# Re-phasing a five-stage pipeline: software phases per step, PSUM banks per stage, gate weights spread by DMA, the softmax shift as a matmul, fp32 row halves

### What does this kernel compute?

```python
h = gated_conv(x)                                   # A: 9 taps, 128 -> 64, cosine norm, sigmoid gate
h = h + causal_attention(layernorm(h))              # B: 8 heads, no softmax: r = tril(s Q s^T) (s E^T)
h = h + moe(layernorm(h), experts=4, top=2)         # C: shared MLP + 4 experts of 64->128->64->64
h = h + window_attention(layernorm(h))              # D: windows of 64, 8 heads of 8, relative bias, softmax
n = layernorm(h)                                    # E:
gate = n @ gate_w + gate_b                          #   16 experts 64 -> 128 -> 64, the top 2 weighted
moe = sum_k softmax(top2(gate))_k * (relu(n @ w1[e_k] + b1[e_k]) @ w2[e_k] + b2[e_k])
h = h + layernorm(n + moe) * gamma + beta
```

### What was edited?

- Each step has a phase of its own: `E.gate.0+3` works on the group that is three turns ahead of the one the stage would have. Any two steps can stand side by side in a turn, each engine may have another lead, and the orders are new. The residual stream is kept in a ring of groups.
- The banks are dealt out anew: A and B share 0 and 1, D has 2 and 3, E has 4 to 6, C has bank 7 alone, so that each of C's matmul groups waits for the reading of the last.
- The weights of the experts (`w_feats`) are written to DRAM and read back to all rows by DMA (`spread`); the matmuls with `sel_c` and `sel_e` are gone. One VectorE instruction adds the bias and applies the weight to an expert's output in PSUM, where ScalarE had copied it first.
- In D the maximum is subtracted by a matmul with the identity that adds to the scores in PSUM (`shift`), where VectorE had added it; `mix` multiplies each window with its own columns, and `project` yields its result turned, with no `r_out` on TensorE.
- In D and E the products of the normed features, of 64 rows, are plain fp32 on one half of the array's rows (two experts, or q and k, on the two halves), where they were two fp32r matmuls of 128 rows, with the rest of the split in the lower rows. The split of these operands on ScalarE and GpSimd is gone.

```diff
 ORDER = {
     "pe": (
-        "B.to_features.0 B.state.0 B.query.0 B.query.1 B.query.2 D.to_features.0 B.query.3 D.window_q.0 "
-        "D.window_k.0 B.omega.0 E.to_features.0 D.window_v.0 E.gate.0 B.zed.0 E.expert_in.0 D.score.0 B.omega.1 "
...
+        "D.window_q.0+3 D.window_k.0+3 E.to_features.0+3 B.zed.1+3 D.window_v.0+3 E.gate.0+3 B.r.0+3 "
+        "E.expert_in.0+3 B.r_out.0+3 C.h2_shared.0+3 D.score.0+3 E.expert_in.1+3 E.weights.0+3 A.conv_load.0+3 "
+        "C.mlp_out.0+3 C.r_out.0+3 D.shift.0+3 A.conv.0+3 D.flip.0+3 D.score.1+3 E.expert_out.0+3 E.expert_in.2+3 "
...
+        "D.mix.1+3 E.expert_out.1+3 E.expert_in.3+3 E.expert_out.2+3 D.flip.2+3 E.expert_in.4+3 E.expert_out.3+3 "
+        "D.score.3+3 E.expert_in.5+3 C.h1_shared.0+4 D.shift.3+3 E.expert_out.4+3 E.expert_in.6+3 E.expert_out.5+3 "
...
+    "sp": (
+        "C.spread.0+10 A.load.0+11 E.store.0+9 E.spread.0+10 "
     ),
...
-def schedule(name, active):
+def schedule(name):
 
     for word in ORDER[name].split():
         s, step, k = word.split(".")
-        if "ABCDE".index(s) in active:
-            yield step, "ABCDE".index(s), int(k)
+        ahead = int(k[1:] or 0)
+        yield step, "ABCDE".index(s), int(k[0]), ahead
+
+
+TURNS = [s - ahead for name in ORDER for _, s, _, ahead in schedule(name)]
+FIRST, LAST = min(TURNS), max(TURNS)
+STEADY = LAST + 1
+RING = LAST - FIRST + 2
...
-            def iteration(it, active):
-                n = Counts(eng, it)
-                for step, s, k in schedule(name, active):
+            def iteration(it):
+                counts = {}
+                for step, s, k, ahead in schedule(name):
+                    if isinstance(it, int) and not 0 <= it + ahead - s < NG:
+                        continue
                     if step in steps:
-                        steps[step](n, it, s, k)
-
-            for t in range(STAGES):
-                iteration(t, range(0, t + 1))
-            with eng.Fori(STAGES, NG) as it:
-                iteration(it, range(STAGES))
-            for t in range(NG, NG + STAGES - 1):
-                iteration(t, range(t - NG + 1, STAGES))
+                        n = counts.setdefault(ahead, Counts(eng, it, ahead))
+                        steps[step](n, it + ahead if ahead else it, s, k)
+
+            for t in range(FIRST, STEADY):
+                iteration(t)
+            with eng.Fori(STEADY, NG + FIRST) as it:
+                iteration(it)
+            for t in range(NG + FIRST, NG + LAST):
+                iteration(t)
...
+            def spread(n, it, s, k):
+
+                sp.wait_ge(w_feats_made[s], n(s))
+                sp.dma_start(w_rows[s].ap(), w_feats[s][0:NE[s], :]).then_inc(w_kept[s], 16)
+                sp.wait_ge(w_kept[s], n(s, 16))
+                rows = w_rows[s].ap().rearrange("(j i) t -> i j t", i=2)
+                for i in range(2):
+                    sp.dma_start(w_all[s][64 * i:64 * i + 64, :].rearrange("f (j t) -> f j t", t=N),
+                                 rows[i].unsqueeze(0).to_broadcast([64, NE[s] // 2, N])).then_inc(w_spread[s], 16)
+
+            run(sp, "sp", {"load": load, "store": store, "spread": spread})
...
             def h1(n, it, s, e):
                 if e == 0:
-                    pe.wait_ge(lg_read[C_], n(C_))
-                elif e == 1:
                     pe.wait_ge(h1s_made, n(C_))
                 else:
-                    pe.wait_ge(h1_made, n(C_, 4, e - 1))
-                two_pass(bank[1 - e % 2][:, 0:N], "w1c", e * 128, feats[C_][:, :]).then_inc(h1_psum, 1)
+                    pe.wait_ge(h1_made, n(C_, 4, e))
+                two_pass(one[:, 0:N], "w1c", e * 128, feats[C_][:, :]).then_inc(h1_psum, 1)
...
             def h2(n, it, s, p):
                 if p == 0:
-                    pe.wait_ge(h1_made, n(C_, 4))
                     pe.wait_ge(w_feats_made[C_], n(C_))
                 else:
                     pe.wait_ge(relu2_made[0], n(C_))
                 for i in range(2):
-                    last = mm(bank[0][64 * i:64 * i + 64, 0:N], pl("w2c", (2 * p + i) * F, F),
+                    last = mm(one[64 * i:64 * i + 64, 0:N], pl("w2c", (2 * p + i) * F, F),
                               hid1[:, (2 * p + i) * N:(2 * p + i + 1) * N], start=True, stop=True)
-                if p == 1:
-                    pe.wait_ge(h2_made[0], n(C_))
-                mm(bank[1][:, 0:N], ex("sel_c", p * 128, 128), w_feats[C_][:, :], start=True,
-                   stop=True).then_inc(h2_psum[p], 1)
+                last.then_inc(h2_psum[p], 1)
 
             def h2_shared(n, it, s, k):
...
             def window_q(n, it, s, k):
                 pe.wait_ge(feats_made[D_], n(D_))
-                two_pass(bank[3][:, 0:N], "wq", 0, feats[D_][:, :]).then_inc(wq_psum, 1)
+                mm(bank[3][:, 0:N], pl("wq")[0:64, :], feats[D_][0:64, :], start=True, stop=True).then_inc(wq_psum, 1)
 
             def window_k(n, it, s, k):
-                two_pass(bank[2][:, 0:N], "wk", 0, feats[D_][:, :]).then_inc(wk_psum, 1)
+                mm(bank[2][:, 0:N], pl("wk")[64:128, :], feats[D_][64:128, :], start=True, stop=True).then_inc(wk_psum, 1)
 
...
-                    pe.wait_ge(s_shifted, n(D_, 4, b))
+                    pe.wait_ge(p_made, n(D_, 4, b))
                 mm(bank[2][:, :], q_bd[:, b * 128:(b + 1) * 128], k_head[:, b * 512:(b + 1) * 512], start=True, stop=False)
                 mm(bank[2][:, :], ex("query"), ex("rel"), start=False, stop=True).then_inc(s_psum, 1)
+
+            def shift(n, it, s, b):
+
+                pe.wait_ge(s_max, n(D_, 4, b + 1))
+                mm(bank[2][:, :], ex("same"), neg_max[:, :].unsqueeze(2).to_broadcast([128, NH1, WS]), start=False, skip_group_check=True,
+                   stop=True).then_inc(s_shifted, 1)
 
...
             def mix(n, it, s, b):
                 pe.wait_ge(pt_made, n(D_, 4, b + 1))
-                for at, w in ((0, None), (128, pl("ones_bd"))):
-                    for p in range(4):
-                        v = v_bd[:, (b * 4 + p) * 32:(b * 4 + p + 1) * 32] if w is None else w
-                        last = mm(bank[3][32 * p:32 * p + 32, at:at + 128], v, probs_t[:, p * 128:(p + 1) * 128],
-                                  start=True, stop=True)
+                for at, ones in ((0, False), (WS, True)):
+                    for w in range(NW):
+                        for p in range(4):
+                            v = pl("ones_bd", 16 * w, 32) if ones else v_bd[:, (b * 4 + p) * VW + 16 * w:(b * 4 + p) * VW + 16 * w + 32]
+                            last = mm(bank[3][32 * p:32 * p + 32, at:at + WS], v, probs_t[:, p * 128 + w * WS:p * 128 + (w + 1) * WS],
+                                      start=(w == 0), stop=(w == 1))
                 last.then_inc(u_psum, 1)
 
             def project(n, it, s, k):
+
                 pe.wait_ge(u_made, n(D_, 4))
-                for half_ in range(2):
-                    last = mm(bank[2][64 * half_:64 * half_ + 64, 0:2 * L], pl("wp"),
-                              mixed[:, :].rearrange("p (b q) -> p b q", b=G)[:, 2 * half_:2 * half_ + 2, tok],
-                              start=True, stop=True)
-                last.then_inc(res_psum[D_], 1)
+                for b in range(G):
+                    for w, rows in ((0, WS), (1, W1N)):
+                        last = mm(bank[2][64 * w:64 * w + rows, b * F:(b + 1) * F], mixed[:, b * WS:b * WS + rows],
+                                  pl("wp", w * F, F), start=True, stop=True)
+                last.then_inc(res_turned[D_], 1)
...
-                    two_pass(bank[4 + e % 2][:, 0:N], "w1e", e * 128, feats[E_][:, :]).then_inc(e_psum[e % 4], 1)
+                    rows = slice(64 * (e % 2), 64 * (e % 2) + 64)
+                    mm(bank[4 + e % 2][:, 0:N], pl("w1e", e * 128, 128, rows=rows), feats[E_][rows, :], start=True,
+                       stop=True).then_inc(e_psum[e % 4], 1)
...
-                mm(bank[6][:, 0:N], ex("sel_e", j * 128, 128), w_feats[E_][:, :], start=True, stop=True)
                 for i in range(2):
                     e = 2 * j + i
                     pe.wait_ge(e_relu[e % 4], n(E_, 4, e // 4 + 1))
-                    last = mm(bank[7][64 * i:64 * i + 64, 0:N], pl("w2e", e * F, F), hid_e[e % 4][:, :],
+                    last = mm(bank[6][64 * i:64 * i + 64, 0:N], pl("w2e", e * F, F), hid_e[e % 4][:, :],
                               start=True, stop=True)
...
-                fn(probs[:, :], shifted[:, :], ACT.Exp).then_inc(p_made, 1)
+                fn(probs[:, :], bank[2][:, :], ACT.Exp).then_inc(p_made, 1)
...
-            def expert_out(n, it, s, j):
-                act.wait_ge(e_out[j % 2], n(E_, 4, j // 2 + 1))
-                act.wait_ge(e_added[j % 2], n(E_, 4, max(j // 2 - 1, 0)))
-                fn(pair_out[j % 4][:, :], bank[7][:, 0:N], ACT.Identity, bias=pl("b2e", j, 1)).then_inc(e_taken[j % 2], 1)
...
             def score(n, it, s, b):
                 dve.wait_ge(s_psum, n(D_, 4, b + 1))
```

(134 more changed lines are left out.)

159 lines of the change are left out of this document (80 added, 79 removed), and 27 rows, old and new, of the table ORDER.

### What does the profiler show before the change?

How to read it: one execution, slowest core, us unless ns; L and a number is a source line. 1 busy time by engine, 2 the same in 40 slices (tenths; PEclk the granted TensorE clock), 3 DMA queues, 4 the chain that set the end, 5 groups by cost and what they waited for, 6 DMA issues and landing times. The chain is left out here.

```text
span 2524.0 us, 40011 instructions
## 1 busy us (share of the span) xinstructions
PE 2238.1 (89%) x12960; PEld 1259.6 (50%) x12960; DVE 1404.9 (56%) x3684; ACT 1313.3 (52%) x2692; POOL 727.4 (29%) x880
## 2 busy tenths in 40 slices
PE   4689999999999999999999999999999999999774
PEld 2345455455555455555545555555555554555442
DVE  2245555665556565555566565556655555656553
ACT  2235555555555555555555554555555555555442
POOL 1012333232223322232332333332332232233222
PEclk7678988998888998889899898889988888999787
DMA  2000000000000000000000000000000000000000
GB/s 81 5 5 5 7 7 6 6 0 6 6 6 6 6 6 0 6 6 6 6 6 1 5 6 6 6 6 6 0 6 6 6 6 6 3 3 3 3 3 4
DMA packets 32021, 17.04 MB, mean 7 GB/s; under 512 B 15600, under 2 KB 31600, under 8 KB 31728
## 3 DMA queue, kind: packets, MB, share of 16 engines
q1 hardware_dynamic: 31984, 16.58, 2.3%
HBM read 12.75 MB, written 3.83 MB: 7 GB/s over the span
## 5 line engine op out<-in xcount | busy, mean ns | idle before, releaser
L1201 POOL TENSOR_TENSOR moe<-moe,pair_out 128x468 f32<-128x468 f32 x192 | 227.4, 1184 | 412.0 <-DVE pair_out L1108 412.0
L889 ACT ACTIVATE hid_e<-bank,plain 128x468 f32<-128x468 f32 x512 | 305.6, 649 | 69.5 <-PE bank L580 66.9
L579 PE MATMUL bank<-feats,split_hi 128*128 128x468 f32 x736 | 329.1, 447 | 6.9 <-ACT hid L834 4.6
L1108 DVE TENSOR_TENSOR pair_out<-pair_out,bank 128x468 f32<-128x468 f32 x256 | 164.2, 642 | 253.5 <-ACT pair_out L898 253.5
L580 PE MATMUL bank<-feats,split_lo 128*128 128x468 f32 x736 | 293.0, 398 | 0.0
L694 PE MATMUL bank<-hid_e,plain 128*64 128x468 f32 x1024 | 259.1, 585 | 0.0
L898 ACT ACTIVATE pair_out<-bank,plain 128x468 f32<-128x468 f32 x256 | 166.0, 649 | 136.6 <-PE bank L694 136.0
L579 PEld LDWEIGHTS bank<-feats,split_hi 128*128 128x128 f32 x736 | 147.7, 201 | 178.5 <-issue 157.6
L1003 DVE TENSOR_TENSOR omega<-bank,plain 128x512 f32<-128x512 f32 x128 | 82.2, 684 | 239.8 <-PE bank L518 239.8
L496 PE MATMUL bank<-keys,plain 64*128 64x468 f32 x256 | 182.7, 898 | 30.9 <-ACT keys L750 24.5
L1162 POOL TENSOR_TENSOR rstd<-var_eps,minus_half 117x4 f32<-117x4 f32 x160 | 173.8, 1086 | 22.7
(11 more groups left out here) (171 smaller groups left out, 4442.3 us busy)
## 6 DMA issues: line engine op xcount, KB each, us to landing
x_in<-x_dram SPq DMA_DIRECT2D x32, 250.0 KB
out_dram<-y_out SPq DMA_DIRECT2D x32, 117.0 KB
h_all<-split_dram SPq DMA_DIRECT2D x1, 1792.0 KB, 7.3
plain<-plain_dram SPq DMA_DIRECT2D x1, 1696.0 KB, 10.9
h_all<-exact_dram SPq DMA_DIRECT2D x1, 960.0 KB, 12.7
```

Source lines behind the costliest of these rows:

```text
L579: mm(to, hi(name, at, 128), v, start=True, stop=False)
L889: fn(hid_e[e % 4][:, :], bank[4 + e % 2][:, 0:N], ACT.Relu, bias=pl("b1e", e, 1)).then_inc(e_relu[e % 4], 1)
L1108: v.tensor_tensor(pair_out[j % 4][:, :], pair_out[j % 4][:, :], bank[6][:, 0:N], ALU.mult)\
L1201: g.tensor_tensor(moe[:, :], moe[:, :], pair_out[j % 4][:, :], ALU.add).then_inc(e_added[j % 2], 1)
```

### What were the times without the change?

| | before |
| --- | --- |
| median of 3 runs | 2522.77 us (2521.85 to 2529.84) |
| the profiled execution: time, span | 2525.77 us, 2524.0 us |
| TensorE matmul (PE) busy | 2238.1 us, 89% of the span, 12960 instructions |
| TensorE weight load (PEld) busy | 1259.6 us, 50% |
| VectorE (DVE) busy | 1404.9 us, 56% |
| ScalarE (ACT) busy | 1313.3 us, 52% |
| GpSimd (POOL) busy | 727.4 us, 29% |
| TensorE's granted clock, mean of the span | 0.876 |

### What was predicted before the run?

TensorE was taken to set the pace at 74.3 us a turn: 17.7 us saved (clock, idle, 0/1 matmuls), less 1.7 shift, 1 mix and 1.0 waits, net 14; times 32 is 448 us, giving 2070 us, range 1960 to 2220.

### Did it help?

New time over old: 0.9381, so faster.

The kernel takes 2369.59 us (2363.03 to 2371.84, 4 runs) where it took 2523.62 us (2521.85 to 2529.84, 4 runs): ratio 0.9381, 95% interval [0.9356, 0.9407]. The time lies above the range of the prediction.

A forecast was written before the change was run, and what follows sets the result against it.

The forecast's parts named there:

- For waits that stay or come new (C in one bank, the round through DRAM) I leave 1.0 us: TensorE's turn: allowance of 1.0 us for waits remaining or new, from C's single bank and the weights' DRAM round.
- idle time was to fall: TensorE's steady turn: 4.9 us are idle, and most of these waits go as free phases interleave C's serial steps.
- strongest way to a slower end: Late DRAM round blocks VectorE, TensorE idles, clock stays low longer: 6 us more a turn, about 2710 us; slower 0.05.
- The clock term: After the wait ending C's chain: 20.6 us at clock 0.59 would be about 12.2 at full, gaining 8.4 a turn.
- The removed matmuls: The 0/1 matmuls on TensorE: 110.2 and 31.5 us over 32 groups go, saving 4.4 us a turn.
- The additions: Work added on TensorE: four shift matmuls a turn, 1.7 us, and twice as many mix matmuls, an estimated 1 us.
- The doubled number of matmuls in the mix: Mix on TensorE: twice as many matmuls, adding an estimated 1 us a turn.
- Row halves: Products on half the array's rows: taken as even, two in about 1 us at full clock.

### Why was the prediction wrong, and where it was right?

The prediction took 14 us off each of 32 turns, for 2070 us with a range from 1960 to 2220; the measured turn is 4.7 us shorter, and the time is 2369.59 us. The direction was right, and the gain was a third of the forecast.

**The main cause of the measured outcome.** The change takes waits and low clock away from the end of C's chain, and gives much of that back in a new wait, for the round of E's gate weights through DRAM. The first is shown by two runs: the old kernel with 18 filler matmuls in the waits around that chain takes 2358.55 us, about as much gained as by the whole change; and where the changed kernel (with no wait for gate weights) has C's last steps put back in one block, it takes 2388.81 instead of 2163.19 us (there TensorE's waits come back, 5.4 us a turn, and hardly the low clock). The second is shown by the changed kernel with the round moved ahead of the load of x and the store of the result on its queue: 2194.14 us, 175 us less. With that one swap the forecast range would have held the time.

**The step that failed: "For waits that stay or come new (C in one bank, the round through DRAM) I leave 1.0 us".** TensorE idles 8.5 us a mean turn. It was 5.6 before, so idle time was to fall by 4 us and rose by 3. About 4 of the 8.5 are the wait for VectorE behind the late weights; when the weights come in time they are gone, and 4.5 are left. C's one bank, the other new wait that the step names, makes 1.2. The rest are waits for VectorE's normalising and others. The late weights also cost a second fall of the clock, 3.4 us at 0.54 behind the wait in the turn that was read from the trace, and together they are worth the 6.3 us by which the turn shrinks with the swap (69.6 to 63.3). The prediction had this chain, with VectorE standing in its fixed order in front of a late round and TensorE idle behind it, as its strongest way to a slower end, and priced it at 2710 us; as a part of a faster end it was given almost nothing. The order, though not its price, could have been read from SyncE's list of steps: the round's write stands behind a load and a store on one queue, and in the round there is a write that must land before the read begins.

**How the round came to be late.** In that turn VectorE asks for the weights 13.8 us after ScalarE has copied them out of PSUM, and the round takes 18 us, of which 6.2 pass before the read is issued. Put first on the queue, its write lands in 1.5 us instead of 4.4, the read is issued 1.6 us after the write, and the round takes about 12 us. The Trainium skill, "DMA: Bandwidth & Descriptors", section "Queues, rings and completion order", says that each DMA engine consumes the descriptors of a ring in ring order; the 4.4 and the 1.5 us of the same write agree with it. Whether the load or the store is what holds it up was not tried apart.

**The clock term was right in kind, and somewhat too large.** It was read from one turn, as 20.6 us at 0.59, worth 8.4 us; the run with fillers puts it at about 6.2, by an estimate of what the fillers themselves take. The granted clock of the steady part went from 0.90 to 0.96 with the change and to 1.00 once the weights came in time.

**The removed matmuls were sized about twice too large.** The prediction took 4.4 us a turn from the records' durations. Ten such matmuls put back cost 2.3 us a turn (74 us in all): records of matmuls overlap, so that TensorE's busy time grew by 3.5 us only, and 1.3 us of that fell into waits that TensorE had anyway.

**The additions: nothing shows that they were sized badly, and no run takes one out.** The shift's records are 1.9 us a turn, against the 1.7 forecast, and both go by records, which were too high a price for the removed matmuls. The doubled number of matmuls in the mix costs nothing that shows (107.1 us busy, against 106.9 us for half as many), where 1 us was allowed. Row halves are about the even exchange that was forecast: two experts take 0.99 us from start to start in the changed kernel's trace, against 0.95 with two passes each.

**Where luck helped.** The forecast leaves 59.3 us of work in a turn, and with the weights in time it is 58.8. By the estimates above that is in part luck: the old turn would have 62.4 us of work at full clock, where the forecast's sum starts from 61.0, and 3.6 of these were saved by all removed and added work together, where the forecast had 1.7.

**What stays open.** Even with the weights in time TensorE idles 4.5 us a turn: 1.3 for VectorE's normalising, 1.2 for the reading of C's bank, the rest for VectorE's `omega`, C's output and others. Of the 124 us between 2194 and 2070, the turn (63.3 us, where the forecast gives 60.3) makes 96, and some 20 lie at the start and the end (in the last three turns VectorE still waits 22.8 us for the weights). The effects do not add up exactly: C's free steps (7.1 us a turn by the run with the block), the removed matmuls (2.3) and the late weights (6.3 lost) give 3.1 us, not 4.7.

### What carries over to other kernels?

When a product is replaced by a DMA round, write the round out as a chain of issue, landing, issue and landing, look at what stands before it on the queue, and compare its end with the first step that needs it; an order on the queue that costs nothing to change was worth 175 us here. When a bound engine is to get work taken away, price the work by running it, not by the sum of its records, which was twice too large here. And where TensorE's clock falls behind a wait, matmuls that nobody reads show in one run about what the fall costs; here 18 of them a turn made the old kernel 162 us faster.

### What did the runs show of the hardware that was not expected?

Short waits had unlike sequels for the clock. In the old kernel a stretch of 6.6 us with TensorE busy for 3.9 of them, and no wait above 1.63 us, was followed by 20.6 us at 0.59, mostly the lower of the two levels (1.2 GHz):

```profile
1009.80:1016.40 6.60, 3.90 (x26) 2.06 (x26) 5.65 (x13) 1.52 (x3) 2.46 (x3) 1.00 0.08 17
```

With C's tail in one block, a stretch of 9.7 us with 5.94 busy and five waits of 0.55 to 0.88 us ran at 1.00 throughout and was followed by full clock, while one wait of 1.79 us later in the turn was followed by 4.3 us at 0.60. And 1.9 MB read back in each turn beside the matmuls, 45 GB/s in the steady part, did not keep TensorE from 93% busy time at full clock (the changed kernel without the wait for E's weights).
